# Reordering normalise and add in the two LayerNorm-and-residual loops of a transformer layer

## The diff under test

In both loops the normalise of a tile is recorded one iteration earlier, right behind the add of the tile before, and the statistics of a further tile are recorded behind it. The loads keep their place ahead of the stores.

```diff
--- before.py
+++ after.py
@@ -1186,17 +1186,21 @@
                               lambda qk=qk: attn_out.ap[:, qk * p.D:(qk + 1) * p.D],
                               mv, rstd, epsb)
 
-            ld(0)
-            st_attn(0)
-            if n > 1:
-                ld(1)
-            for qk in range(n):
-                xt, mv, rstd = xrot[qk % 3]
+            def norm_attn(qk):
+                _, mv, rstd = xrot[qk % 3]
                 emit_normalize(attn_out,
                                lambda qk=qk: attn_out.ap[:, qk * p.D:(qk + 1) * p.D],
                                mv, rstd, attn_out,
                                attn_out.ap[:, qk * p.D:(qk + 1) * p.D])
 
+            ld(0)
+            st_attn(0)
+            norm_attn(0)
+            if n > 1:
+                ld(1)
+                st_attn(1)
+            for qk in range(n):
+                xt, mv, rstd = xrot[qk % 3]
                 @sec("vector")
                 def _(v, w, qk=qk, xt=xt):
                     xt.rd(w)
@@ -1207,8 +1211,9 @@
                     attn_out.note_read(tk)
 
                 if qk + 1 < n:
-                    st_attn(qk + 1)
+                    norm_attn(qk + 1)
                 if qk + 2 < n:
+                    st_attn(qk + 2)
                     ld(qk + 2)
                 dma_store("sync", x1_spill[qk * 128:(qk + 1) * 128, 0:p.D // 2],
                           xt, xt.ap[:, 0:p.D // 2])
@@ -1453,20 +1458,21 @@
                               lambda qk=qk: down_acc.ap[:, qk * p.D:(qk + 1) * p.D],
                               mv, rstd, epsd)
 
-            ld(0)
-            st_down(0)
-            if n > 1:
-                ld(1)
-            for qk in range(n):
-                xt, mv, rstd = xrot[qk % 3]
+            def norm_down(qk):
+                _, mv, rstd = xrot[qk % 3]
                 emit_normalize(down_acc,
                                lambda qk=qk: down_acc.ap[:, qk * p.D:(qk + 1) * p.D],
                                mv, rstd, down_acc,
                                down_acc.ap[:, qk * p.D:(qk + 1) * p.D])
-                if qk + 1 < n:
-                    st_down(qk + 1)
-                if qk + 2 < n:
-                    ld(qk + 2)
+
+            ld(0)
+            st_down(0)
+            norm_down(0)
+            if n > 1:
+                ld(1)
+                st_down(1)
+            for qk in range(n):
+                xt, mv, rstd = xrot[qk % 3]
 
                 @sec("vector")
                 def _(v, w, qk=qk, xt=xt):
@@ -1476,6 +1482,12 @@
                                              down_acc.ap[:, qk * p.D:(qk + 1) * p.D]))
                     xt.note_write(tk)
                     down_acc.note_read(tk)
+
+                if qk + 1 < n:
+                    norm_down(qk + 1)
+                if qk + 2 < n:
+                    st_down(qk + 2)
+                    ld(qk + 2)
 
                 dma_store("sync", out_d[qk * 128:(qk + 1) * 128, 0:p.D // 2],
                           xt, xt.ap[:, 0:p.D // 2])
```

## The program it belongs to

```python
def _layernorm(x, axis=-1, eps=1e-5):
    m = jnp.mean(x, axis=axis, keepdims=True)
    v = jnp.var(x, axis=axis, keepdims=True)
    return (x - m) / jnp.sqrt(v + eps)
...
    x = L0_attn_x
    x = x + _layernorm(_L0_attn_ref(_layernorm(x, axis=-1), L0_attn_Wq, L0_attn_Wk, L0_attn_Wv, L0_attn_Wo), axis=-1)
    x = x + _layernorm(_L0_ffn_ref(_layernorm(x, axis=-1), L0_ffn_W_up, L0_ffn_W_gate, L0_ffn_W_down), axis=-1)
    return x
```

## Where the time went without the edit

| | before |
|---|---|
| median of 2 runs | 3398.39 us (3395.11 to 3401.68) |
| the profiled execution's own time | 3408.33 us |
| its span on the slowest core, core 4 | 3406.8 us |
| spans of the 8 cores | 3379.0 to 3406.8 us |
| TensorE / VectorE / ScalarE busy | 76% / 43% / 32% |
| loop `emit_x1_ln2` (first statistics to last copy of a transpose) | 1738.7 to 1893.5 us |
| loop `emit_final` (first statistics to the end) | 3323.9 to 3406.8 us |

### Its profile

The page is one execution under the profiler, slowest core; times in us unless marked ns, Lnnn a source line. Parts: engine busy times, 40 slices in busy tenths (PEclk is TensorE's granted clock), DMA queues, the critical chain, the costliest instruction groups (busy, mean ns, idle before and its releaser), DMA issues.

```text
span 3406.8 us, 37170 instructions; the slowest of 8 cores (3379.0 to 3406.8 us)
## 1 busy us (share of the span) xinstructions
PE 2576.3 (76%) x12132; PEld 1256.3 (37%) x12132; DVE 1453.1 (43%) x1884; ACT 1088.2 (32%) x1205; POOL 314.1 (9%) x593
## 2 busy tenths in 40 slices
PE   3467868688587686776632699999999999999990
PEld 2333344254253352422211344444444444444440
DVE  4533434434434434440134444445454545354535
ACT  3421112412312313300013553525252526261612
POOL 1000110110110110001100110101010101010100
PEclk9578778798897897859965899999999999999995
DMA  4459855656656655413332653536262627262615
GB/s 131 132 161 243 214 142 161 210 149 186 198 138 201 185 135 195 168 47 42 41 90 96 206 171 106 191 94 189 87 196 86 209 70 214 66 211 71 209 50 160
DMA packets 136954, 498.18 MB, mean 146 GB/s; under 512 B 15728, under 2 KB 40304, under 8 KB 112192
## 3 DMA queue, kind: packets, MB, share of 16 engines
q1 hardware_dynamic: 54176, 297.89, 26.1%
q0 software_dynamic: 82592, 197.93, 23.5%
HBM read 512.46 MB, written 16.84 MB: 155 GB/s over the span
## 4 chain that ended last, share of the span: by engine, by line
PE 43%; DMA 17%; DVE 16%; issue 12%; ACT 10%; POOL 1%; DVEq 1%; ACTq 0%; POOLq 0%; SPq 0%
PE R L1500 43%; DVE arena_d L1500 4%; DVE arena_b L1500 4%; ACT qmC L1500 4%; DMA arena_x<-GateL 3%; DVE stripB L1500 2%; ACT stripA L1500 2%; ACT arena_d L1500 2%; DMA arena_x<-UpL 2%; DVE stats L1500 2%; DMA hbufB<-WoR 2%; DMA wqkD<-WqL 2%; DMA arena_x<-xs 1%; DVE absP L1500 1%; DMA hbufA<-WoR 1%
## 5 line engine op out<-in xcount | busy, mean ns | idle before, releaser
L1500 PE MATMUL R<-arena_c,arena_d 128*128 128x512 bf16 (+3 forms) x4480 | 1025.0, 382 | 65.9 <-DVE arena_d L1500 47.2
L1500 PEld LDWEIGHTS R<-arena_c,arena_d 128*128 128x128 bf16 x4480 | 440.6, 99 | 623.1 <-issue 132.1
L1500 PE MATMUL R<-arena_b,arena_d 128*128 128x512 bf16 x2048 | 448.4, 382 | 17.0 <-DVE arena_d L1500 17.0
L1500 DVE TENSOR_REDUCE absP<-arena_x 128x1 f32<-128x2048 f32 x128 | 291.5, 2281 | 197.5 <-DMA arena_x<-UpL 118.7
L1500 ACT ACTIVATE arena_d<-arena_x,s_up 128x1024 bf16<-128x1024 f32 x128 | 146.4, 1143 | 607.4 <-DVE arena_d L1500 594.5
L1500 PEld LDWEIGHTS R<-arena_b,arena_d 128*128 128x128 bf16 x2048 | 201.1, 98 | 264.3 <-issue 27.5
L1500 PE MATMUL R<-arena_d,arena_a 128*128 128x256 bf16 x2048 | 229.2, 276 | 19.8 <-DMA arena_d<-WvR 19.8
L1500 PE MATMUL R<-stripB,ones 128*128 128x512 bf16 x192 | 65.9, 403 | 235.6 <-ACT stripB L1500 235.5
L1500 DVE CAST arena_d<-R 128x256 bf16<-128x256 f32 (+1 forms) x192 | 98.6, 513 | 330.5 <-PE R L1500 329.7
L1500 DVE TENSOR_TENSOR down_acc<-down_acc,R 128x2048 f32<-128x2048 f32 x56 | 128.1, 2287 | 233.2 <-PE R L1500 233.2
L1500 PE MATMUL R<-ident_b,arena_x 128*128 128x128 f32 x352 | 83.9, 418 | 187.2 <-ACT arena_x L1500 158.3
(11 more groups left out here) (160 smaller groups left out, 2703.3 us busy)
## 6 DMA issues: line engine op xcount, KB each, us to landing
arena_x<-UpL SPq DMA_DIRECT2D x64, 1024.0 KB, 5.9
arena_x<-GateL SPq DMA_DIRECT2D x64, 1024.0 KB, 5.8
arena_x<-DownR SPq DMA_DIRECT2D x64, 1024.0 KB, 5.8
arena_x<-UpL SPq DMA_DIRECT2D x128, 512.0 KB, 4.7
arena_x<-GateL POOLq DMA_DIRECT2D x128, 512.0 KB, 4.8
arena_x<-DownR POOLq DMA_DIRECT2D x128, 512.0 KB, 6.4
arena_d<-WvR POOLq DMA_DIRECT2D x128, 64.0 KB, 4.9
arena_x<-xs SPq DMA_DIRECT2D x11, 512.0 KB, 4.2
```

The lines of the kernel that those rows point to most:

```text
L1500: ins = getattr(eng, m)(*a, **k)
```

## Forecast, written ahead of the run

The prediction took a serial chain through VectorE, ScalarE and TensorE to bound each tile of the loop behind the attention. About 20 us saved less 15 us lost gave 3398.4 - 5 = 3393 us, put at 3394, between 3384 and 3405 us.

## Timing with the edit

About level: a run takes 0.31% less time than it did.

| | before | after |
|---|---|---|
| median of all executions | 3419.8 us (42 executions) | 3399.72 us (43 executions) |
| ratio to the kernel before | 1 | 0.9969, 95% interval 0.9956 to 0.9982 |
| profiled execution, its span on the slowest core | 3406.8 us, core 4 | 3391.9 us, core 5 |
| loop `emit_x1_ln2`, first statistics to first pass of the next stage, median of 8 cores | 155.0 us | 149.9 us |
| loop `emit_final`, first statistics to the end, median and range of 8 cores | 86.8 us (82.9 to 91.2) | 82.7 us (81.9 to 90.1) |

The ratio says 0.31% faster, 10.5 us of 3399 us, with an interval of 6.1 to 15.0 us. That is well within 2%.

What follows compares the result with a forecast made beforehand.

Steps and rivals of the forecast that it cites:

- The saving and the price in the loop: Loop behind the attention: adds start 2.9 us earlier on 7 tiles, statistics 2.5 us later on 6; net about 5 us gained.
- Nothing moves in the final loop: Final loop: each engine gets the same sequence, loads and stores keep their order, later adds wait for loads anyway; no gain.
- The store behind the load: Rival: GpSimd's half store stands behind a later tile's load half; ScalarE's second normalise waits 1 to 2 us per tile; about 3402 us.
- The size of the whole: Whole kernel: 3398.4 less the net 5 us gives 3393 us, put at 3394 us; 98% chance of within 2%.

## Afterwards

### Why the prediction was right in its mechanism and short in its size

**The main cause.** The change moves a wait and removes little of it, and so the kernel is only 0.31% faster. Before, VectorE stood idle for ScalarE's normalise ahead of each of 8 adds, 21.3 us in the loop behind the attention; after, it stands idle for the same normalise ahead of 7 statistics, 16.3 us, on every core. The statistics read another tile of `attn_out` than the normalise writes, but waits are kept for the whole buffer. The loop went from 155.0 to 149.9 us. With the statistics recorded ahead of the normalise, on top of the change, the idle time ahead of them fell to 2.3 us (measured on every core) and the loop to 142.6 us: that the wait had been moved, and costs time where it stands, is shown.

**The saving and the price in the loop: right.** The forecast was 2.9 us saved for each of 7 adds and 2.5 us lost for each of 6 statistics, 5 us in all. Measured: the add starts 0.61 us behind the start of the last copy of the transposes in place of 3.52 us (2.91 us saved), the statistics 4.70 us behind the add in place of 2.21 us (2.49 us lost), and the loop is 5.1 us shorter. With this loop reordered alone it took 150.5 us.

**Nothing moves in the final loop: right.** The new text records the same order on every engine. With this loop's edit alone the kernel measured 0.9998 of the time before (0.9971 to 1.0025).

**The store behind the load: rightly kept as the rival only.** The forecast named a store that would hold up ScalarE's second normalise by 1 to 2 us on every tile and make the kernel slower. Its premise came true: GpSimd's half of the store was issued 5.1 us behind the add in place of 2.9 us, on average over tiles 2 to 6. But the moved wait held ScalarE's second normalise back by 2.5 us as well, so the later store cost next to nothing: ScalarE's waits for the store averaged 6.8 us over the loop after and 7.3 us before, most of it about 5 us on the last tile in both. The cost was one step away. With the statistics recorded ahead of the normalise as well, those waits averaged 17.3 us and took back about half of the 14 us of idle time that had gone from ahead of the statistics. With the stores also ahead of the loads they averaged 11.4 us, and the loop came to 136.4 us.

**The size of the whole: too small, and this is the step that failed.** The sum of the prediction, 3398.4 less 5 us, carried the loop's net gain over to the kernel's time as it stood. The loop did give 5.1 us, but the kernel's time fell by 10.5 us (6.1 to 15.0). So the last step failed: it took the slowest core's time to move by what the loop gives and by nothing else, with no term for scatter, that is, for which core is the slowest and when it reaches the loop.

The two profiled executions show how little such a difference says of the change. Their slowest cores lie 14.9 us apart (3406.8 and 3391.9 us); 9.8 us of that were there when the cores reached the first changed instruction (1738.7 and 1728.9 us), and 3.2 us arose in the loop. A second comparison of the same kernels on another chip gave 0.9994, 2 us with an interval from 11 us faster to 7 us slower, and one with the loop behind the attention reordered alone 0.9965. The mean over all cores fell by 1.9 us in the former and by 7.3 us in the latter, each with a standard error of 2.2 to 2.4 us, about the 5 us of the loop on average. With the statistics ahead of the normalise, and then the stores ahead of the loads too, that mean fell by 14.0 and 17.7 us, where the loop was 12.4 and 18.6 us shorter than before: averaged over the cores, the kernel follows the loop.

Where the slowest core took the rest of the 10.5 us is open. No stage but the loop is shorter in every profile after, and the rest of the program is unchanged. That it is scatter among cores which reach the loop 24 to 37 us apart, in the three profiles of the two kernels before and after, is the likely reading. It is not shown, and the interval of the first comparison, which scatter of its runs should already widen, leaves 5 us out.

### What to carry to other kernels

Moving an instruction off the place where its engine waits pays only for what the wait does not find again further on: list what now stands behind the moved producer, and whether the dependency on it is one of data or of bookkeeping. Here an exchange of two calls, statistics ahead of the normalise, shortened the loop by a further 7.3 us, more than the 5.1 us of the change itself. And when a compute chain is shortened, look at the store whose source buffer is overwritten next, for the store's issue may be bound to a load that was not moved. And read a gain of a few us from the length of the changed stretch on every core, for the slowest core's total hides it here.

### What the runs showed that was not expected

- Identical instructions took quite different times. The final loop, the same in all kernels, took 81.9 to 92.3 us by core and execution. The stretch ahead of the first changed instruction ended between 1702.8 and 1750.9 us.
- A store issued earlier did not release ScalarE earlier by as much. Issued 2.8 us after the start of the add, with SyncE's half of a load right behind it, GpSimd's half released ScalarE 6.9 us later; issued 5.1 us after the add, behind both load halves, 5.8 us later (means over tiles 2 to 6 of all cores). That load and store slow each other is argued, and no run isolates it.
- The last tile's store made ScalarE's normalise wait 4.9 to 5.8 us in both kernels, on every core, before and after. Loads of the next stage's weights stand right behind it (core 5, after):

```profile
1864.49 0.53 POOL L1512 DMA_DIRECT2D x_spill<-arena_x  x1 [13.29 <-DVE arena_x L1512]
1864.50 50.29 SPq L1512 DMA_DIRECT2D arena_x<-UpL  x8
...
1873.22 2.09 ACT L1512 ACTIVATE arena_x<-arena_x,nmrB,rstdB 128x2048 f32<-128x2048 f32 x1 [5.64 <-DMA x_spill<-arena_x]
```

The SPq row puts eight loads together: two are issued by 1865.7 us, while the store is under way, and the other six only from 1882.6 us, after ScalarE has gone on. The store took 8.7 us to release ScalarE. What it would take without those two loads was not tried.
